# Second-layer weights split during the last output tiles, the last two steps gated by VectorE, GpSimd's tail reordered

## The edit

Three things are edited, all in the last 90 us. The last two steps of the last group get skip term and gate from VectorE (`skip_and_gate`), where GpSimd had made the gate product. In GpSimd's tail, the splits of output tiles 0 and 1 stand ahead of the two sums of squares. The weights of the f2 layer are split inside the Mamba2 block, between the output tiles, all remainders by GpSimd, into memory that the step constants and projection weights have left; in f2 the splits and the waits for them are gone, and the exponentials of the first router half stand ahead of the rounding of tiles 6 and 7. VectorE's order of group sums and layer-norm statistics in the tail is changed too.

```diff
+    m.decay_at = nc.sbuf_base
...
         if half_done:
-            base_raw, a_raw, lb_raw = early.base_raw, early.a_raw, early.lb_raw
-            base_in, a_in, lb_in = early.base_in, early.a_in, early.lb_in
-            routers = 0
+            base_hi, base_lo, a_hi, a_lo, lb_hi, lb_lo = (early.base_hi, early.base_lo, early.a_hi, early.a_lo,
+                                                          early.lb_hi, early.lb_lo)
         else:
+            base_hi, base_lo = ([a[:, k, :] for k in range(KT)] for a in (
+                sb("base_hi", [P, KT, HID], F32R), sb("base_lo", [P, KT, HID], F32R)))
+            a_hi, a_lo = (sb(f"a_{n}", [P, KT, LORA], F32R) for n in ("hi", "lo"))
...
+                pool.wait_ge(s["ra_hi"], 2)
+                nc.gpsimd.tensor_tensor(a_lo[:, :, :], a_raw[:, :, :], a_hi[:, :, :].bitcast(F32),
+                                        ALU.subtract).then_inc(s["ra_lo"], 1)
+                for k in (0, 2):
+                    pool.wait_ge(s["b_hi"], k + 1)
+                    nc.gpsimd.tensor_tensor(base_lo[k], base_raw[:, k, :], base_hi[k].bitcast(F32),
+                                            ALU.subtract).then_inc(s["b_lo"], 1)
+                pool.wait_ge(s["b_hi"], KT + 1)
+                nc.gpsimd.tensor_tensor(lb_lo[:, :], lb_raw[:, :], lb_hi[:, :].bitcast(F32),
                                         ALU.subtract).then_inc(s["b_lo"], 1)
...
             if half_done:
                 logits_to_sbuf(0)
                 ln.normalise(act, 6)
-                round_base()
+                ln.root(act, 2)
                 ln.round(act, 4)
                 ln.round(act, 5)
-                ln.root(act, 2)
                 ln.normalise(act, 7)
-                round_lora_b()
+                exponentials(0)
                 ln.round(act, 6)
                 ln.round(act, 7)
             else:
...
...
             if half_done:
-                round_a()
                 early.sums.add_quads(dve, NG, 7)
                 early.sums.add_group(dve, NG, 7)
                 early.sums.wait(dve, NG, 7)
                 ln.statistics(7)
                 ln.variances(dve, 2)
-                remainder_base(1)
                 ln.scales(dve, 2)
-                remainder_base(3)
                 ln.remainder(dve, 4)
                 ln.remainder(dve, 5)
             else:
...
             def lora_a_products(h):
-                pe.wait_ge(s["ra_lo"], routers + 1)
+                if not half_done:
+                    pe.wait_ge(s["ra_lo"], 2)
...
             def base(t):
                 pe.wait_ge(ln.s["hlo"], t + 1)
-                pe.wait_ge(s["b_lo"], 2)
-                pe.wait_ge(s["b_lo2"], 2)
+                if not half_done:
+                    pe.wait_ge(s["b_lo"], 2)
+                    pe.wait_ge(s["b_lo2"], 2)
...
+
+
+        def at(name, shape, place):
+            return nc.alloc_sbuf_tensor_at(f"early_{name}", shape, F32R, offset=place)
+
+        size = HID * 4
+        base_hi = at("base_hi", [P, KT, HID], m.decay_at)
+        base_lo = at("base_lo", [P, KT, HID], ip.w_at)
+        self.base_hi, self.base_lo = ([a[:, k, :] for k in range(KT)] for a in (base_hi, base_lo))
+        self.a_hi, self.a_lo = (at(f"a_{n}", [P, KT, LORA], ip.w_at + (KT + i) * size)[:, :, :]
+                                for i, n in enumerate(("hi", "lo")))
+        self.lb_hi, self.lb_lo = (at(f"lb_{n}", [P, HID], ip.w_at + (KT + 2 + i) * size)[:, :]
+                                  for i, n in enumerate(("hi", "lo")))
+
+    def round_base(self, act, k):
+        act.wait_ge(self.base_in, 16)
+        self.nc.scalar.activation(self.base_hi[k], self.base_raw[:, k, :], ACT.Copy).then_inc(self.s["early_hi"], 1)
+
+    def round_lora(self, act):
+        act.wait_ge(self.a_in, 16)
+        self.nc.scalar.activation(self.a_hi, self.a_raw, ACT.Copy).then_inc(self.s["early_hi"], 1)
+        act.wait_ge(self.lb_in, 16)
+        self.nc.scalar.activation(self.lb_hi, self.lb_raw, ACT.Copy).then_inc(self.s["early_hi"], 1)
+
+    def remainder_base(self, pool, k):
+        pool.wait_ge(self.s["early_hi"], k + 1)
+        self.nc.gpsimd.tensor_tensor(self.base_lo[k], self.base_raw[:, k, :], self.base_hi[k].bitcast(F32),
+                                     ALU.subtract).then_inc(self.s["early_lo"], 1)
+
+    def remainder_lora(self, pool):
+        pool.wait_ge(self.s["early_hi"], KT + 1)
+        self.nc.gpsimd.tensor_tensor(self.a_lo, self.a_raw, self.a_hi.bitcast(F32),
+                                     ALU.subtract).then_inc(self.s["early_lo"], 1)
+        pool.wait_ge(self.s["early_hi"], KT + 2)
+        self.nc.gpsimd.tensor_tensor(self.lb_lo, self.lb_raw, self.lb_hi.bitcast(F32),
+                                     ALU.subtract).then_inc(self.s["early_lo"], 1)
 
...
                 if more:
                     for st in range(2):
                         mask_second(g + 1, st)
-                gate_y(g, STEPS - 2)
-                gate_y(g, STEPS - 1)
-                if more:
+                    gate_y(g, STEPS - 2)
+                    gate_y(g, STEPS - 1)
                     remainder_w(WPG * (g + 1) + 3)
-                split_tile(g + 1, 0)
-                sum_squares(g, STEPS - 2)
-                sum_squares(g, STEPS - 1)
-                if more:
+                    split_tile(g + 1, 0)
+                    sum_squares(g, STEPS - 2)
+                    sum_squares(g, STEPS - 1)
                     remainder_w(WPG * (g + 1) + 4)
-                split_tile(g + 1, 1)
-                if not more:
-                    for p in range(2, XT):
-                        split_tile(NG, p)
+                    split_tile(g + 1, 1)
+                else:
+                    split_tile(NG, 0)
+                    split_tile(NG, 1)
+                    sum_squares(g, STEPS - 2)
+                    sum_squares(g, STEPS - 1)
+                    pool.wait_ge(s["gate"], 1 + STEPS * NG)
+                    split_tile(NG, 2)
+                    early.remainder_base(pool, 0)
+                    split_tile(NG, 3)
+                    early.remainder_base(pool, 1)
+                    early.remainder_base(pool, 2)
+                    split_tile(NG, 4)
+                    early.remainder_base(pool, 3)
+                    split_tile(NG, 5)
+                    split_tile(NG, 6)
+                    early.remainder_lora(pool)
+                    split_tile(NG, 7)
 
...
                     round_tile(NG, 0)
                     square(g, STEPS - 1)
                     keep_first_quad(g, STEPS - 1)
-                    for p in range(1, 4):
-                        round_tile(NG, p)
+                    round_tile(NG, 1)
+                    round_tile(NG, 2)
+                    act.wait_ge(s["const"], 1 + CONSTS * NG)
+                    early.round_base(act, 0)
+                    early.round_base(act, 1)
+                    round_tile(NG, 3)
+                    early.round_base(act, 2)
+                    early.round_base(act, 3)
                     root(g)
                     for p in range(4, 7):
                         round_tile(NG, p)
+                    act.wait_ge(s["gate"], 1 + STEPS * NG)
+                    act.wait_ge(s["wlo"], 1 + WPG * NG)
+                    early.round_lora(act)
                     next_ln.root(act, 0)
                     next_ln.normalise(act, 0)
                     next_ln.normalise(act, 1)
...
+            def skip_and_gate(g, st):
+
+                i, j = st % 2, st // 2
+                dve.wait_ge(s["y"], 1 + STEPS * g + st + 1)
+                dve.wait_ge(s["yg"], 1 + STEPS * g + st)
+                x = acc[:, st % 4, :, :].rearrange("p b t -> p (b t)")
+                nc.vector.scalar_tensor_tensor(Y_BANK[i][:, :], x, dh[:, j:j + 1], Y_BANK[i][:, :],
+                                               ALU.mult, ALU.add).then_inc(s["ysb"], 1)
+                dve.wait_ge(s["ysb"], 1 + STEPS * g + st + 1)
+                dve.wait_ge(s["sg"], 1 + STEPS * g + st + 1)
+                dve.wait_ge(s["ylo"], 1 + STEPS * g + XT)
+                nc.vector.tensor_tensor(y[:, st, :], Y_BANK[i][:, :], sg[:, i, :], ALU.mult).then_inc(s["yg"], 1)
 
...
             def tail(g, more):
-                skip_y(g, STEPS - 2)
-                skip_y(g, STEPS - 1)
                 if more:
+                    skip_y(g, STEPS - 2)
+                    skip_y(g, STEPS - 1)
                     head_constants(g + 1)
                     taps(g + 1, 2)
                     taps(g + 1, 3)
...
                     silu_conv(g + 1, 5)
                     turn_squares(g + 1, 1)
                 else:
+                    for st in (STEPS - 2, STEPS - 1):
+                        skip_and_gate(g, st)
                     add_quads(NG, 0)
                     add_quads(NG, 1)
                     mean_square(g)
...
                     add_group(NG, 0)
                     add_group(NG, 1)
                     for n in (2, 3):
```

(58 more changed lines are left out.)

## What the kernel has to compute

```python
def _L0_ffn_ref(x, base_W, router_W, lora_A, lora_B):
    base = jnp.einsum('bsd,od->bso', x, base_W)
    logits = jnp.einsum('bsd,ed->bse', x, router_W)
    probs = jax.nn.softmax(logits.astype(jnp.float32), axis=-1)
    top_vals, top_idx = jax.lax.top_k(probs, TOP_K)
    rw = top_vals / jnp.sum(top_vals, axis=-1, keepdims=True)
    w_dense = jnp.sum(jax.nn.one_hot(top_idx, E, dtype=rw.dtype) * rw[..., None], axis=-2)
    mid = jnp.einsum('bsd,edr->bser', x, lora_A) * w_dense[..., None]
    return base + SCALING * jnp.einsum('bser,erd->bsd', mid, lora_B)

# in the Mamba2 block, behind the scan that gives y (8 groups of 1024 channels)
yg = y * jax.nn.silu(gate)
rstd = jax.lax.rsqrt(jnp.mean(jnp.square(yg.reshape(Bsz, S, NG, GROUP)), axis=-1, keepdims=True) + EPS)
return (yg.reshape(Bsz, S, NG, GROUP) * rstd).reshape(Bsz, S, INTER) * norm_w @ out_proj_w.T

x = x + 0.5 * _L0_ffn_ref(_layernorm(x), ...)
x = x + _L0_attn_ref(_layernorm(x), ...)
x = x + 0.5 * _L0_ffn_ref(_layernorm(x), ...)
```

## Baseline

| | |
|---|---|
| median of three runs | 1529.77 us |
| profiled execution | 1528.7 us, span 1526.9 us |
| TensorE matmul busy | 1484.1 us (97%) |
| VectorE, ScalarE, GpSimd busy | 1291.0, 1017.4, 1151.8 us |
| mean granted TensorE clock | 0.991 |
| load of the f2 base weights, 1024 KB | issued at 1443.23 us, 4.7 us to landing |
| first matmul of the f2 block | 1476.51 us |

### Its profile

The page is one execution under the profiler, slowest core; times in us unless marked ns, Lnnn a source line. Parts: engine busy times, 40 slices in busy tenths (PEclk is TensorE's granted clock), DMA queues, the critical chain, the costliest instruction groups (busy, mean ns, idle before and its releaser), DMA issues. The chain is left out here.

```text
span 1526.9 us, 24483 instructions
## 1 busy us (share of the span) xinstructions
PE 1484.1 (97%) x7784; PEld 1219.2 (80%) x7784; DVE 1291.0 (85%) x1648; ACT 1017.4 (67%) x2154; POOL 1151.8 (75%) x917
## 2 busy tenths in 40 slices
PE   6979899999999999999999999999999999999998
PEld 4767788888888888888888888888888888888776
DVE  6689987998789987998789887998799988998675
ACT  4466777667766777667776777667776777667540
POOL 3016997699958997699858997699859997699830
PEclk9989999999999999999999999999999999999999
DMA  3026552544434442544434442544434442544201
GB/s 126 1 89 191 178 158 84 166 152 152 133 111 152 152 153 77 168 150 152 135 112 153 149 151 77 175 148 151 142 110 150 150 150 78 172 151 143 94 15 56
DMA packets 165680, 198.79 MB, mean 130 GB/s; under 512 B 21040, under 2 KB 86576, under 8 KB 165296
## 3 DMA queue, kind: packets, MB, share of 16 engines
q1 hardware_dynamic: 165552, 197.22, 39.6%
HBM read 160.98 MB, written 36.18 MB: 129 GB/s over the span
## 5 line engine op out<-in xcount | busy, mean ns | idle before, releaser
L166 PE MATMUL bank<-h_hi,mx_w_hi 128*128 128x512 f32 x1152 | 458.6, 398 | 4.7 <-POOL mx_w_lo L920 3.8
L167 PE MATMUL bank<-h_lo,mx_w_hi 128*128 128x512 f32 x1152 | 449.9, 391 | 0.0
L168 PE MATMUL bank<-h_hi,mx_w_lo 128*128 128x512 f32 x1152 | 449.1, 390 | 0.0
L976 DVE SCALAR_TENSOR_TENSOR mx_acc<-bank,mx_cw,mx_acc 128x510 f32<-128x510 f32 (+2 forms) x480 | 354.9, 745 | 44.8 <-ACT mx_acc L961 30.6
L1541 DVE TENSOR_TENSOR mx_mix<-mx_mix,mx_cbt 128x1536 f32<-128x1536 f32 x128 | 272.6, 2135 | 34.9 <-ACT mx_mix L1359 34.9
L1349 ACT ACTIVATE mx_mix<-mx_csb,ncs 128x256 f32<-128x256 f32 x512 | 217.9, 498 | 120.8 <-PE bank L1736 117.6
L166 PEld LDWEIGHTS bank<-h_hi,mx_w_hi 128*128 128x128 f32 x1152 | 217.0, 188 | 56.2 <-POOL mx_w_lo L920 4.1
L1233 POOL TENSOR_TENSOR mx_y<-mx_y,mx_sg 128x512 f32<-128x512 f32 x128 | 248.5, 1962 | 13.1 <-DVE mx_y L1549 13.0
L168 PEld LDWEIGHTS bank<-h_hi,mx_w_lo 128*128 128x128 f32 x1152 | 216.9, 188 | 46.0
L920 POOL TENSOR_TENSOR mx_w_lo<-mx_w_raw,mx_w_hi 128x512 fp32r<-128x512 f32 x144 | 187.6, 1304 | 85.5 <-ACT mx_w_hi L915 85.0
L167 PEld LDWEIGHTS bank<-h_lo,mx_w_hi 128*128 128x128 f32 x1152 | 217.2, 189 | 42.2
(11 more groups left out here) (171 smaller groups left out, 2245.5 us busy)
## 6 DMA issues: line engine op xcount, KB each, us to landing
mx_csb<-cs_rows SPq DMA_DIRECT2D x128, 512.0 KB, 4.1
mx_w_raw<-in_w_in SPq DMA_DIRECT2D x144, 256.0 KB, 3.9
x_squares<-mx_th SPq DMA_DIRECT2D x128, 256.0 KB, 2.0
mx_xd<-x_squares SPq DMA_DIRECT2D x512, 64.0 KB, 2.0
mx_wo_raw<-in_w_out SPq DMA_DIRECT2D x64, 256.0 KB, 4.2
res<-in_x SPq DMA_DIRECT2D x8, 256.0 KB, 4.7
out<-res SPq DMA_DIRECT2D x8, 256.0 KB, 2.0
f_base_raw<-in_base_wt SPq DMA_DIRECT2D x1, 1024.0 KB, 7.7
```

Of the source, the lines that this page charges most:

```text
L166: nc.tensor.matmul(out, w_hi, x_hi, start=first, stop=False)
L167: nc.tensor.matmul(out, w_hi, x_lo, start=False, stop=False)
L168: return nc.tensor.matmul(out, w_lo, x_hi, start=False, stop=last)
L976: self.nc.vector.scalar_tensor_tensor(dst, src[:, :, 0:SEQ - k], self.cw[:, c, TAPS - 1 - k:TAPS - k], dst, ALU.mult, ALU.add).then_inc(s[ ...
```

## Expected

TensorE was taken to bound the kernel except for a few idle places: 1.72 + 0.72 + 1.65 + 1.44 + 1.7 = 7.2 us, plus two waits of about 0.6, less 0.9, net 7.5 off 1529.8: 1522.3 us, range 1519.3 to 1525.6.

## Timing with the edit

New time over old: 0.997, so close to no change.

The changed kernel takes 1522.59 us (median of 20 runs, 1519.76 to 1531.38) against 1529.21 us before (20 runs, 1527.65 to 1531.02). The ratio of the times, over all runs, is 0.997, 95% interval 0.9961 to 0.9979, so in this set the change is a gain of 0.2 to 0.4%. But the runs do not scatter around their median. Thirteen lie between 1519.8 and 1522.8 us, six between 1529.1 and 1531.4 us, one at 1525.7 us. The kernel before shows no such split.

A forecast was written before the change was run, and what follows sets the result against it.

The forecast's parts named there:

- The two waits ahead of output tiles 0 and 1: End of the last group: TensorE's waits of 1.72 and 0.72 us for GpSimd's splits go, worth 2.4 us.
- The block of the second feed-forward layer: There TensorE's waits for a base remainder (1.65 us) and router weights (1.44 us) end, and the clock stays full (1.7 us).
- Two shorter waits: Two further waits, of about 0.6 us each, should close as well; the prediction does not place them.
- New waits from GpSimd's six extra subtractions: Between the output splits: six more GpSimd subtractions, and VectorE's sums perhaps slower beside them, cost 0.9 us.
- The way to the other side: Tail: six subtractions (7.6 us) delay output splits and stretch VectorE's sums; half the gain kept, 1533.6 us; chance of slower 0.02.

The follow-up runs named there:

- the repetition: The changed kernel as it stands, measured once more against the kernel before: 12 runs, eleven from 1528.4 to 1531.6 us and one at 1521.12 us; ratio 1.0004.

## Review

### Why the prediction held, and which step of it did not

The forecast was 1522.3 us, 7.5 us less than the 1529.8 us of before, with a range of 1519.3 to 1525.6 us. The median of 20 runs is 1522.59 us, 6.6 us less than the 1529.21 us of before. The main cause of the gain is the idle time of TensorE that the change closes in the last 90 us. It shows in full in 15 of the 32 runs of the changed kernel, the lower group: their median of 1521.71 us is 7.5 us under the 1529.21 us. The other 17 runs, the upper group, have a median of 1530.60 us. In both traces of that group one sum on VectorE is held for 6.39 us while GpSimd's operations run without a gap, and all of the gain is gone. Below, the block is the second feed-forward layer, and the tail is the stretch from VectorE's skip of the second-last step to the block's first matmul.

That the median lies in the range is in part luck. The forecast had one group of times, and 14 of the first 20 runs were in the lower one. In the repetition 11 of 12 were in the upper one, the median was 1530.63 us and the ratio 1.0004, and the forecast would have missed. The size of the sum for the lower group is in part luck too: the gain in the block was put too low and the loss in the tail too low, and the two made up for each other.

- **The two waits ahead of output tiles 0 and 1, taken as 2.4 us.** Right. With the gate on VectorE and the splits ahead of the sums of squares, and nothing else changed, the kernel took 1527.02 us, 2.1 us less than the kernel before measured beside it (1529.11 us); the interval of the ratio (0.9979 to 0.9997) allows 0.5 to 3.2 us.
- **The block of the second feed-forward layer, taken as 1.65 us for the base remainder, 1.44 us for the router's weights and 1.7 us for the clock, together 4.8 us.** Right in mechanism, too small in size. With GpSimd's base remainders set apart, each alone between two output splits, so that VectorE was not held, the block took 44.29 us. With the old block it had taken 50.39 us in the trace of the kernel before and 52.31 us in that with the gate part alone, so 6.1 to 8.0 us went. The position of one small exponential is the larger part: put back behind two roundings, it made the kernel 3.4 us slower (1524.83 against 1521.44 us, where the two terms for it, 1.44 and 1.7 us, make 3.1 us), VectorE stood for 5.14 us, and the granted clock fell to a mean of 0.83 over 10 us again; without that wait it was 1.00 from 1480 to 1500 us. The rest is not shown by an edit of its own. The kernel with the exponential put back is 4.1 us below the kernel before, the one with the gate part alone 2.1 us; the 2.0 us between them are what the moved splitting of the weights brings net of its cost in the tail, with VectorE's new order in it.
- **Two shorter waits, taken as about 0.6 us each.** In the trace of the kernel before they are 0.57 us for the layer norm and 0.63 us in the block. Both are gone with GpSimd's subtractions set apart, but there TensorE waited 1.80 us at the entry of the block, where it had waited 1.16 us before, and 1.81 us for a bank.
- **New waits from GpSimd's six extra subtractions, taken as 0.9 us.** This is the step that failed. Even where VectorE is not held, the tail is 33.94 us (subtractions set apart) or 34.96 us (one subtraction added, the two engines taking turns) against 32.65 us with the gate part alone, so 1.3 to 2.3 us go back. The larger part of the 1.3 us is not GpSimd's. ScalarE rounds two pieces of the weights (1.14 us) ahead of the square root that VectorE needs for its group sums, VectorE waits 1.44 us for it instead of 0.40 us, and its first sum starts 1.04 us later in the tail. The sum of the forecast had no term for ScalarE's roundings. In the upper group 8.9 us more are lost: the tail is 41.33 us, TensorE is idle for 4.72 us, its granted clock has a mean of 0.66 from 1460 to 1470 us, and the entry of the block waits for 3.69 us instead of 1.16 us.
- **The way to the other side, with a chance of 2%: GpSimd's subtractions stretch VectorE's sums, 1533.6 us.** This is near to what happens in the upper group, at 1530.60 us; 17 of 32 runs lie there, and the two of them that were traced show it. But it was priced as the length of all six subtractions, while one sum is held, for as long as GpSimd has no gap. In the kernel before, one operation of GpSimd beside a sum had lengthened it from 0.75 to 1.77 us.

That GpSimd's unbroken run is what holds VectorE rests on one edit: with the same operations, but the base remainders set apart so that GpSimd must wait 0.89 us near the moment when VectorE asks, the two sums took 2.09 us instead of 7.05, and five of five runs lay from 1520.20 to 1522.32 us, while eleven of twelve of the changed kernel on that chip lay above 1528 us. Two more kernels with the subtractions set apart had none in the upper group either, so it is none of 18 runs against 17 of 32. Why some runs of the changed kernel escape stays open. Making the run one operation longer moved the upper group by 0.8 us with a spread of 2.8 us; that fits and proves little.

On sharing, the Trainium skill, SBUF — State Buffer, "Who interferes with whom", says that a VectorE instruction with two inputs in SBUF contends with a GpSimd instruction that reads SBUF. The traces agree: the held sum reads two tensors in SBUF, while VectorE's addition from a PSUM bank took 0.69 us at 1452.14 us beside a GpSimd remainder from 1452.33 us. The same page, "SBUF: two separate sides", says that the one that starts first keeps the ports for its whole instruction. By that alone the sum would have waited for the rest of one operation of 1.27 us. The trace of a lower run, taken with one subtraction added, agrees: the first sum took 1.38 us. The two upper traces do not agree: there it waited through the operation under way and four more.

The one part of VectorE's new order that was put back did neither good nor harm that can be measured: with the addition of tile 4 back ahead of the statistics, the kernel with the subtractions set apart took 1520.98 us instead of 1521.44 us, and its tail 34.02 instead of 33.94 us.

### What to carry to other kernels

Filling an engine's idle gaps is not free when a second engine got its turns in those gaps: before GpSimd is packed without a pause, look for VectorE operations with two SBUF inputs that fall into the packed stretch and lie on the path, and keep a gap or a PSUM operand for them. When a change leaves two groups of times, compare the traces by stage and look for one instruction whose longest time is many times its median (here 6.39 against 0.75 us). A tiny operation in the wrong place of an in-order engine can be dear: one exponential of 0.23 us behind two roundings cost 3.4 us, as the first rounding itself stood for 4.35 us waiting for TensorE and a table load of 1.28 us came behind. And when work is moved into the idle time of several engines, each of them needs a term: here ScalarE's part of the moved splitting, which had none, delayed the path by about 1 us.

### What was not expected of the hardware

- A VectorE operation of 0.74 us was held for 6.39 us, through five GpSimd operations that followed one another without a gap, twice in two traces and to within 0.01 us alike; in a third trace of almost the same program the engines took turns, although VectorE had asked at the same point (0.42 and 0.43 us into GpSimd's operation, and 0.47 us).
- The same program fell into the upper group in 6 of 20 runs, then in 11 of 12. What sets the share was not found.
- The idle time itself was only a part of the cost. TensorE stood for 4.72 us until 1463.63 us; the granted clock was at 0.50, the lower of its two levels (1.2 of 2.4 GHz), from 1462 to 1468 us, and matmuls took 0.63 instead of 0.39 us. In the second trace, behind the same idle time, it was there for a shorter while, with a mean of 0.83 instead of 0.66 from 1460 to 1470 us.
